# Flamingo block on one core: the routing weights of the first experts spread by pairs of 32-row products, the second bias as one product

## The chip, the core and the metric

The kernel runs on one core of a Trainium2 chip. The core has TensorE for matrix products (PE in the profile, with its weight loads as PEld), VectorE (DVE), ScalarE (ACT), GpSimd (POOL) and SyncE (SP), which here issues the DMAs. Each engine works through its own list of instructions in order; semaphores order the engines against each other. PE reads SBUF and writes PSUM, eight banks of 512 numbers in each of 128 partitions.

The metric is the device time of one execution in microseconds. A profile was taken of one execution; "span" is the time from its first instruction to its last.

## The reference

Four residual steps on x (32 batches of 128 rows of 128 numbers), each with a layer norm ahead and a gate tanh(g) behind:

```python
x = x + tanh(g_xattn[0]) * L0_xattn(layernorm(x), ctx, ...)     # one head
x = x + tanh(g_ffn[0])   * L0_ffn(layernorm(x), ...)            # 8 experts, the best 2 count
x = x + tanh(g_xattn[1]) * L1_xattn(layernorm(x), ctx, ...)     # 16 heads, key mask
x = x + tanh(g_ffn[1])   * L1_ffn(layernorm(x), ...)            # 8 experts + a shared one
```

The change lies in the second step:

```python
probs = softmax(input @ Wg)                      # 8 experts
top_vals, top_idx = top_k(probs, 2); top_vals /= sum(top_vals)
scores = sum(onehot(top_idx) * top_vals)         # per token: 8 weights, two not zero
h = relu(xm @ W1[e] + b1[e])                     # 256 hidden numbers
y = h @ W2[e] + b2[e]
out = sum over e of y * scores[e]
```

## The kernel before

The 32 batches are taken four at a time: eight groups of 512 tokens. The kernel has four stages, one for each step (in the code a, b, c and d), and each stage is a software pipeline over the groups, written once per engine. There is no scheduler: the order on an engine is the order in which its Python functions emit instructions. `pe_b`, `act_b`, `dve_b` and `pool_b` are the first experts. Their `step(a, m, t)` works on three groups: `m` is the group whose experts are computed, `a` the next one, whose routing weights are made ready, and `t` the one before, which is finished.

Products are in fp32r, each as three of them (`product3`, L414 to L416): an operand is split into a high and a low part, and high x high, high x low and low x high are summed in PSUM. All of them stream 512 columns.

For each expert `e` of group `m`, PE does
- `up`: two halves of the hidden layer, three products each, into the banks `Z[e % 2]` (`hidden_of`), and then the **spread**: one product of a selection matrix `sel0[:, e, :]` with `st`, which puts the weight of expert `e` for each token into all 128 partitions of the bank `SBC[e % 2]` (L957);
- `down` for the expert three places back (`LAG`): six products into `Y`. Ahead of the first expert of a group `Y` is begun with the second bias times the weights, one product with the high part of b2 and one with its low part (L965, L966).

ScalarE applies bias and relu (`relu`, L1023, two instructions) and later copies the high part of the scaled result (`act_high`, L901). VectorE multiplies by the spread weight (`scale`, L1083) and makes the low part (`dve_low`, L907). `scale` of an expert needs its relu and its spread; a spread needs its bank free, that is, the `scale` of two experts back (`xb.before(pe, xb.scaled, g, e, 2)`).

The weights come to `st` in three steps: VectorE places the eight high and the eight low parts of each token in columns 0 to 7 and 32 to 39 of `ss` (`dve_place`, L884 and L885), PE transposes the four tiles (`pe_place`, L890), ScalarE copies them to `st` (`act_place`, L895). So rows 0 to 7 of `st` hold high parts and rows 32 to 39 low parts, and `sel0` for expert `e` has ones in rows `e` and `32 + e`. The same `ss` and `st` serve the second experts, with the shared expert's gate in columns 8 and 40.

At three places PE waits for others: `y_back` (L916) turns the finished output of the group before and waits for ScalarE's `st` of the next group, as both use the bank MISC; `place` (L890) waits for VectorE's placing; and at the entry of the stage `hidden_of` of the first two experts of group 0 is done ahead, before `place` of group 0. At that time VectorE is still routing the first seven groups (`route.first`, `route.second`, `route.weights` in the last steps of `dve_a`), then copies the last logits (L409), and then begins `dve_b`.

The wait of `pe_b` before the change:

```python
pe.wait_ge(s_split, NG)
pe.wait_ge(ln1.lo_done, NG)
```

Of the kernel before, what the change touches and what calls it, by code (L numbers as in the profile page):

```python
# [23 lines left out]
F32 = mybir.dt.float32  # L24
# [8 lines left out]
P = 128  # L33
D = 128
NB = 32
TG = 4
# [5 lines left out]
E = 8  # L42
# [12 lines left out]
TAKEN = -3.0e38  # L55
KS = 3 * HQ * DH


# [96 lines left out]
def flamingo_kernel(nc, x, ctxT, mask, gates, ident_in, rank_in, weights, wq0, wk0, wv0T,  # L155
# [14 lines left out]
    def sem(name):  # L170
        return ctx.enter_context(nc.semaphore(name))

    with ctx:
# [8 lines left out]
        sc_h = sb("sc_h", [P, NB, E], F32R)  # L182
        sc_l = sb("sc_l", [P, NB, E], F32R)
# [49 lines left out]
        ss = sb("ss", [P, 2, TG, P])  # L233
# [611 lines left out]
        class ExpertPass:  # L845
# [34 lines left out]
            def dve_place(self, v, a):  # L880
                p = a.parity
                if not (a.i is None and a.c < 2):
                    v.wait_ge(self.st_ready, a.at(1, -1))
                v.tensor_copy(ss[:, p, :, 0:E], sc_h[:, a.tiles(), :].bitcast(F32))  # L884
                v.tensor_copy(ss[:, p, :, 32:32 + E], sc_l[:, a.tiles(), :].bitcast(F32)).then_inc(self.ss_ready, 1)  # L885

# [47 lines left out]

        c_prepare = {}

        def pe_b(pe):
            pe.wait_ge(s_split, NG)
            pe.wait_ge(ln1.lo_done, NG)

            def hidden_of(g, e):
# [8 lines left out]
            def up(g, e):  # L950
                q = e % 2
                if not (xb.first(g) and e < 2):
                    hidden_of(g, e)
                if e == 0:
                    pe.wait_ge(xb.st_done, g.at(1, 1))
                xb.before(pe, xb.scaled, g, e, 2)
                pe.matmul(SBC[q], sel0[:, e, :], st[:, g.parity, :], start=True, stop=True).then_inc(xb.bc_ready, 1)  # L957

            def down(g, e):
                q = e % 2  # L960
                if e == 0:
                    if not xb.first(g):
                        pe.wait_ge(xb.y_done, g.at(1, 0))

                    pe.matmul(Y, b2h, st[:, g.parity, :], start=True, stop=False)  # L965
                    pe.matmul(Y, b2l, st[:, g.parity, :], start=False, stop=False)  # L966
                xb.before(pe, xb.lo_done, g, e, 0)
                for c in range(HC):
                    ins = product3(pe, Y, w1s(w2h, e, c), w1s(w2l, e, c), Bb["hh"][:, q, c, :], Bb["hl"][:, q, c, :],
                                   start=False, stop=(e == E - 1 and c == HC - 1))  # L970
                ins.then_inc(xb.used, 1)
# [13 lines left out]
            def step(a, m, t):  # L985
                for e in range(E if m else LAG):
                    if m:
                        up(m, e)
                    if m and e == (4 if a else 5) and t:
                        y_back(a, m, t)  # L990
                    g, k = xb.prev(m, t, e, LAG)
                    if g:
                        down(g, k)
                    if m and not a and e in (0, 2):
                        c_prepare["pe"](pe, e // 2)
                    if m and e == 2 and a:
                        place(a)
                    if m and e == 7 and t:
                        ln2.pe_transpose(pe, t)
# [54 lines left out]
        def dve_b(v):  # L1054
# [20 lines left out]

            v.wait_ge(s_pool, 2)

            def scale(g, e):
# [644 lines left out]
        def dve_gate(v):  # L1723
# [5 lines left out]
                          sg_gate_h[:].bitcast(F32).unsqueeze(1).broadcast_to([P, 2 * TG, 1]))  # L1729
            v.tensor_copy(ss[:, :, :, 32 + E:33 + E].rearrange("p a b c -> p (a b) c"),  # L1730
                          sg_gate_l[:].bitcast(F32).unsqueeze(1).broadcast_to([P, 2 * TG, 1]))
# [192 lines left out]
```

## Time and profile before

| | |
|---|---|
| median of 3 runs (lowest to highest) | 712.69 us (711.29 to 715.35) |
| the profiled execution: span, the only time the page gives for it | 713.0 us |
| PE, matrix products | 636.3 us busy, 89% of the span |
| PEld, weight loads | 499.7 us, 70% |
| VectorE | 541.7 us, 76% |
| ScalarE | 428.6 us, 60% |
| GpSimd | 119.0 us, 17% |
| chain that ended last, by engine | PE 72%, DVE 15%, ACT 4%, issue 4% |

The stages follow each other: the first attention to about 119 us, the first experts to about 338, the second attention to about 552, the second experts to the end. PE's share of busy time is a mean over them. In the rows below a line of the timeline has the start in us, the length in us, the engine, the line of the kernel, the operation, the tiles written and read, and how many such instructions are merged; brackets say how long the engine was idle before, and what ended that. Products are pipelined: a row's length is the time of one product from start to end, and the next may start before that.

### The profile page before, as it was taken

How to read it: one execution, taken by the hardware profiler on the slowest of the kernel's cores; microseconds unless marked ns; L12 is line 12 of the kernel's file. 1: busy time of each engine (PE TensorE's matmuls, PEld its weight loads, DVE VectorE, ACT ScalarE, POOL GpSimd, SP SyncE). 2: the span in 40 equal slices, each digit the busy share in tenths (PEclk: the TensorE clock that was granted, in tenths of full speed). 3: DMA queues.
4: the chain of work that ended last, by engine and by line, in shares of the span. 5: the costliest groups of instructions: out<-in, count | busy, mean ns of one | idle time of the engine just before them, and what ended most of it. 6: DMA issues, size and time to landing. Idle time of an engine off the chain costs nothing.

```text
span 713.0 us, 12515 instructions
## 1 busy us (share of the span) xinstructions
PE 636.3 (89%) x4078; PEld 499.7 (70%) x4078; DVE 541.7 (76%) x1235; ACT 428.6 (60%) x667; POOL 119.0 (17%) x143
## 2 busy tenths in 40 slices
PE   4766876999999999998599999999997799999996
PEld 3655664778778778776477767777765667788884
DVE  1666566889889879877578787787787569988885
ACT  3353331877777777775277776776775265555553
POOL 4756440110000000000500222022022100000000
PEclk9697655999999999999699999999999699999999
DMA  4422000000000000010244223323400000000000
GB/s 157 122 90 83 32 11 0 1 0 1 2 0 0 0 0 0 0 53 29 70 106 129 81 73 106 101 69 87 118 2 1 0 1 8 24 16 15 15 16 29
DMA packets 23708, 29.38 MB, mean 41 GB/s; under 512 B 3313, under 2 KB 17522, under 8 KB 23666
## 3 DMA queue, kind: packets, MB, share of 16 engines
q1 hardware_dynamic: 23666, 28.84, 14.0%
q8 instruction: 23, 0.38, 0.2%
q14 instruction: 19, 0.16, 0.1%
HBM read 19.99 MB, written 8.85 MB: 40 GB/s over the span
## 4 chain that ended last, share of the span: by engine, by line
PE 72%; DVE 15%; ACT 4%; issue 4%; POOL 2%; DMA 1%; SPq 0%; DVEq 0%; POOLq 0%; ACTq 0%
PE psum L414 13%; PE psum L416 13%; PE psum L415 13%; PE psum L1290 5%; PE psum L1305 3%; DVE c_mx L1461 3%; PE psum L1280 2%; DVE c_sm L1467 2%; PE psum L362 2%; PE psum L557 2%; PE psum L1281 2%; PE psum L957 2%; PE psum L1636 2%; PE psum L576 1%; PE psum L1330 1%
## 5 line engine op out<-in xcount | busy, mean ns | idle before, releaser
L414 PE MATMUL psum<-xh,w_hi 128*128 (+1 forms) x248 | 102.6, 414 | 0.4 <-ACT b_hr L1023 0.4
L1402 ACT ACTIVATE c_pt<-psum 77x512 f32<-77x512 f32 x128 | 74.7, 586 | 46.9 <-PE psum L1290 46.9
L415 PE MATMUL psum<-xl,w_hi 128*128 (+1 forms) x248 | 99.1, 400 | 0.0
L416 PE MATMUL psum<-xh,w_lo 128*128 (+1 forms) x248 | 98.9, 399 | 0.0
L1023 ACT ACTIVATE b_hr<-psum,b1s 128x512 f32<-128x512 f32 x128 | 80.8, 685 | 15.6 <-PE psum L416 15.5
L907 DVE TENSOR_TENSOR b_hl<-b_hs,b_hh 128x1024 fp32r<-128x1024 f32 x64 | 78.2, 1221 | 15.5 <-ACT b_hh L901 15.5
L1083 DVE TENSOR_TENSOR b_hs<-b_hr,psum 128x1024 f32<-128x1024 f32 x64 | 77.8, 1215 | 14.6 <-ACT b_hr L1023 13.0
L901 ACT ACTIVATE b_hh<-b_hs 128x1024 fp32r<-128x1024 f32 x64 | 67.9, 1061 | 33.2 <-PE psum L416 33.1
L1290 PE MATMUL psum<-ident,c_pf 128*77 128x128 f32 x512 | 74.8, 283 | 0.3 <-ACT c_pt L1402 0.3
L1290 PEld LDWEIGHTS psum<-ident,c_pf 128*77 128x77 f32 x512 | 58.3, 150 | 14.7 <-issue 10.2
L1461 DVE TENSOR_REDUCE c_mx<-psum 128x8 f32<-128x616 f32 x64 | 50.9, 795 | 18.9 <-PE psum L1281 18.5
L1407 ACT ACTIVATE c_pf<-c_sm,zero_col,exp_scale 128x616 f32<-128x616 f32 x64 | 57.4, 896 | 11.9 <-DVE c_sm L1467 11.7
L1467 DVE TENSOR_TENSOR c_sm<-psum,c_mx 128x616 f32<-128x616 f32 x64 | 51.2, 800 | 6.5
L414 PEld LDWEIGHTS psum<-xh,w_hi 128*128 128x128 f32 x248 | 47.8, 193 | 11.0 <-ACT b_hr L1023 0.9
L416 PEld LDWEIGHTS psum<-xh,w_lo 128*128 128x128 f32 x248 | 47.2, 190 | 11.5
L415 PEld LDWEIGHTS psum<-xl,w_hi 128*128 128x128 f32 x248 | 47.6, 192 | 9.4
L1693 ACT ACTIVATE d_hr<-psum 128x512 f32<-128x512 f32 x56 | 33.5, 598 | 33.2 <-PE psum L416 33.0
L1280 PE MATMUL psum<-mask_bf,ident_bf 128*128 128x312 bf16 x128 | 39.4, 314 | 15.2 <-DVE c_sm L1467 12.8
L901 ACT ACTIVATE d_hh<-d_hs 128x512 fp32r<-128x512 f32 x56 | 35.4, 632 | 29.0 <-DVE d_hs L1748 17.5
L414 PE MATMUL psum<-b_hh,w_hi 128*128 128x512 f32 x128 | 51.1, 399 | 0.9 <-DVE b_hl L907 0.9
L416 PE MATMUL psum<-b_hh,w_lo 128*128 128x512 f32 x128 | 50.6, 396 | 0.0
L415 PE MATMUL psum<-b_hl,w_hi 128*128 128x512 f32 x128 | 50.4, 394 | 0.0
(208 smaller groups left out, 1251.2 us busy)
## 6 DMA issues: line engine op xcount, KB each, us to landing
w_hi<-c_q_spread SPq DMA_DIRECT2D x24, 256.0 KB
stage<-in_weights SPq DMA_DIRECT2D x8, 576.0 KB, 4.0
c_q_spread<-w_hi SPq DMA_DIRECT2D x7, 512.0 KB, 3.1
ctxg<-in_ctxT SPq DMA_DIRECT2D x16, 156.0 KB, 4.3
c_k_spread<-w_lo SPq DMA_DIRECT2D x8, 312.0 KB, 2.2
x_all<-in_x SPq DMA_DIRECT2D x8, 256.0 KB, 2.9
out_dram<-x_all SPq DMA_DIRECT2D x8, 256.0 KB, 2.3
c_kb<-c_k_spread SPq DMA_DIRECT2D x48, 39.0 KB
```

The costliest lines, as they stand in the source:

```text
L414: pe.matmul(o, wh, h, start=start, stop=False)
L415: pe.matmul(o, wh, l, start=False, stop=False)
L416: return pe.matmul(o, wl, h, start=False, stop=stop)
L901: a_.activation(*self.high(q), ACT.Copy).then_inc(self.hi_done, 1)
L907: v.tensor_tensor(o, i0, i1, ALU.subtract).then_inc(self.lo_done, 1)
L1023: ins = a_.activation(Bb["hr"][:, q, c, :], Z[q][c], ACT.Relu, bias=b1s[:, e, c:c + 1])
L1083: v.tensor_tensor(Bb["hs"][:, q, :, :], Bb["hr"][:, q, :, :], SBC[q].unsqueeze(1).broadcast_to([P, HC, GT]), ALU.mult).then_inc(xb.scaled, 1)
L1290: ins = pe.transpose(bank[2 + q % 2][0:S2, j * P:(j + 1) * P], pf1[:, h % 2, (q % 2) * HQ + j, :], ident[:])
L1402: a_.activation(pt[:, q % NC4, :], bank[2 + q % 2][0:S2, :], ACT.Copy).then_inc(pt_done, 1)
L1407: a_.activation(pf1[:, h % 2, :, :], sm1[:, h % 2, :, :], ACT.Exp, bias=zero_col[:, 0:1], scale=exp_scale[:, 0:1]).then_inc(s1_exp, 1)
L1461: v.tensor_reduce(mm, s, AX.X, ALU.max).then_inc(s1_max, 1)
L1467: v.tensor_tensor(sm1[:, h % 2, :, :].rearrange("p (k j) s -> p k j s", k=2), s, mm.unsqueeze(3).broadcast_to([P, 2, HQ, S2]), ALU.subtrac ...
```

## The change

Four things change together.

- **The layout.** Low parts are placed in columns 9 to 16 (`LO = E + 1`), and all sixteen are placed twice, from column 0 and from column 32. `st` then holds the weights in rows 0 to 16 and again in rows 32 to 48. `dve_place` keeps two copies, each of twice the width.
- **The spreads.** For an even expert `e`, `spread_two` does the spreads of `e` and `e + 1` one after the other: the first reads rows 0 to 31 of `sel0` and `st` into `SBC[0]`, the second rows 32 to 63 into `SBC[1]`. They stand behind `down` of that step, no longer behind `hidden_of`, and wait for the `scale` of the expert before (`e - 1`).
- **The bias.** VectorE once copies rows 32 to 63 of the low part of b2 over those rows of the high part. One product with `b2h` then sums high and low. `dve_b` begins with that copy, and `pe_b` waits for it (`b2_joined`) before anything else.
- `sel0`, `sel1` and `b2` are laid out for this on the host.

```diff
@@ -54,6 +54,7 @@
 MASK_FILL = -998244352.0
 TAKEN = -3.0e38
 KS = 3 * HQ * DH
+LO = E + 1
 
 
 class Group:
@@ -881,8 +882,10 @@
                 p = a.parity
                 if not (a.i is None and a.c < 2):
                     v.wait_ge(self.st_ready, a.at(1, -1))
-                v.tensor_copy(ss[:, p, :, 0:E], sc_h[:, a.tiles(), :].bitcast(F32))
-                v.tensor_copy(ss[:, p, :, 32:32 + E], sc_l[:, a.tiles(), :].bitcast(F32)).then_inc(self.ss_ready, 1)
+                for half, src in ((0, sc_h), (LO, sc_l)):
+                    o = ss[:, p, :, 0:64].rearrange("p b (r c) -> p b r c", r=2)[:, :, :, half:half + E]
+                    ins = v.tensor_copy(o, src[:, a.tiles(), :].bitcast(F32).unsqueeze(2).broadcast_to([P, TG, 2, E]))
+                ins.then_inc(self.ss_ready, 1)
 
             def pe_place(self, pe, a, misc):
                 pe.wait_ge(self.ss_ready, a.at(1, 1))
@@ -933,10 +936,12 @@
             return w[:, (e * HC + c) * P:(e * HC + c + 1) * P]
 
         c_prepare = {}
+        b2_joined = sem("b2_parts_joined")
 
         def pe_b(pe):
             pe.wait_ge(s_split, NG)
             pe.wait_ge(ln1.lo_done, NG)
+            pe.wait_ge(b2_joined, 1)
 
             def hidden_of(g, e):
                 q = e % 2
@@ -948,13 +953,17 @@
                 ins.then_inc(xb.z_ready, 1)
 
             def up(g, e):
-                q = e % 2
                 if not (xb.first(g) and e < 2):
                     hidden_of(g, e)
+
+            def spread_two(g, e):
                 if e == 0:
                     pe.wait_ge(xb.st_done, g.at(1, 1))
-                xb.before(pe, xb.scaled, g, e, 2)
-                pe.matmul(SBC[q], sel0[:, e, :], st[:, g.parity, :], start=True, stop=True).then_inc(xb.bc_ready, 1)
+                xb.before(pe, xb.scaled, g, e, 1)
+                for r in range(2):
+                    rows = slice(32 * r, 32 * r + 32)
+                    ins = pe.matmul(SBC[r], sel0[rows, e + r, :], st[rows, g.parity, :], start=True, stop=True)
+                ins.then_inc(xb.bc_ready, 2)
 
             def down(g, e):
                 q = e % 2
@@ -963,7 +972,6 @@
                         pe.wait_ge(xb.y_done, g.at(1, 0))
 
                     pe.matmul(Y, b2h, st[:, g.parity, :], start=True, stop=False)
-                    pe.matmul(Y, b2l, st[:, g.parity, :], start=False, stop=False)
                 xb.before(pe, xb.lo_done, g, e, 0)
                 for c in range(HC):
                     ins = product3(pe, Y, w1s(w2h, e, c), w1s(w2l, e, c), Bb["hh"][:, q, c, :], Bb["hl"][:, q, c, :],
@@ -991,6 +999,8 @@
                     g, k = xb.prev(m, t, e, LAG)
                     if g:
                         down(g, k)
+                    if m and e % 2 == 0:
+                        spread_two(m, e)
                     if m and not a and e in (0, 2):
                         c_prepare["pe"](pe, e // 2)
                     if m and e == 2 and a:
@@ -1074,6 +1084,7 @@
                     tail.split(v)
 
             v.wait_ge(s_pool, 2)
+            v.tensor_copy(b2h[32:64, :], b2l[32:64, :].bitcast(F32)).then_inc(b2_joined, 1)
 
             def scale(g, e):
                 q = e % 2
@@ -1727,7 +1738,7 @@
             v.wait_ge(xd.ss_chain, 2)
             v.tensor_copy(ss[:, :, :, E:E + 1].rearrange("p a b c -> p (a b) c"),
                           sg_gate_h[:].bitcast(F32).unsqueeze(1).broadcast_to([P, 2 * TG, 1]))
-            v.tensor_copy(ss[:, :, :, 32 + E:33 + E].rearrange("p a b c -> p (a b) c"),
+            v.tensor_copy(ss[:, :, :, LO + E:LO + E + 1].rearrange("p a b c -> p (a b) c"),
                           sg_gate_l[:].bitcast(F32).unsqueeze(1).broadcast_to([P, 2 * TG, 1]))
 
             xd.dve_place(v, Group(None, 0))
@@ -1879,8 +1890,8 @@
         return o
 
     b2 = z(P, D)
-    b2[0:E] = a["L0_ffn_b2"]
-    b2[32:32 + E] = a["L0_ffn_b2"]
+    for r in (0, LO, 32, 32 + LO):
+        b2[r:r + E] = a["L0_ffn_b2"]
     part = {
         "wg0": router(a["L0_ffn_Wg"]), "b2": b2,
         "w1": a["L0_ffn_W1"].transpose(1, 0, 2).reshape(D, -1),
@@ -1893,11 +1904,11 @@
 
     sel0, sel1 = z(P, E, P), z(P, FC, P)
     for e in range(E):
-        sel0[[e, 32 + e], e, :] = 1.0
+        sel0[[32 * (e % 2) + e, 32 * (e % 2) + LO + e], e, :] = 1.0
     for r in range(FC * P):
         e = r // F1
         if e <= E:
-            sel1[[e, 32 + e], r // P, r % P] = 1.0
+            sel1[[e, LO + e], r // P, r % P] = 1.0
     part["sel0"], part["sel1"] = sel0.reshape(P, -1), sel1.reshape(P, -1)
     rank = np.broadcast_to(np.arange(E, 0, -1).astype(np.float32)[None, :], (P, E))
```

The entry of the first experts. On PE, the turned logits of the last group (L403 before, L404 now) and the first hidden products (L414 and L415 before, L415 and L416 now; the diff shifts line numbers), before the change:

```order
L403 MATMUL psum<-ident,lt_s 128x128 [waits a_router_logits_t_copied]
L403 MATMUL psum<-ident,lt_s 128x128 x3
L414 MATMUL psum<-xh,w_hi 128x512 [waits a_keys_copied,a_values_copied,a_ln0_high_done,a_scores_shifted,a_ln1_low_done,weights_split]
L415 MATMUL psum<-xl,w_hi 128x512
L416 MATMUL psum<-xh,w_lo 128x512
```

and now:

```order
L404 MATMUL psum<-ident,lt_s 128x128 [waits a_router_logits_t_copied]
L404 MATMUL psum<-ident,lt_s 128x128 x3
L415 MATMUL psum<-xh,w_hi 128x512 [waits a_keys_copied,a_ln0_high_done,a_values_copied,b2_parts_joined,a_scores_shifted,a_ln1_low_done,weights_split]
L416 MATMUL psum<-xl,w_hi 128x512
L417 MATMUL psum<-xh,w_lo 128x512
```

The products are the same; the first of them has one more wait, `b2_parts_joined`. The other side of that wait is on VectorE, at the end of the routing chain. Before:

```order
L827 TENSOR_SCALAR stage<-stage,tg 128x224 [waits routing_chain]
L828 CAST sc_h<-stage 128x224 [waits routing_chain]
L830 TENSOR_TENSOR sc_l<-stage,sc_h 128x224 [waits routing_chain]
L409 COPY logits<-psum 128x32 [waits a_router_logits_ready,routing_done]
L884 COPY ss<-sc_h 128x4x8 [waits pool_chain]
L885 COPY ss<-sc_l 128x4x8
L1083 TENSOR_TENSOR b_hs<-b_hr,psum 128x1024 [waits b_spread_ready,b_hidden_read]
```

and now:

```order
L828 TENSOR_SCALAR stage<-stage,tg 128x224 [waits routing_chain]
L829 CAST sc_h<-stage 128x224 [waits routing_chain]
L831 TENSOR_TENSOR sc_l<-stage,sc_h 128x224 [waits routing_chain]
L410 COPY logits<-psum 128x32 [waits a_router_logits_ready,routing_done]
L1087 CAST w_hi<-w_lo 32x128 [waits pool_chain]
L887 COPY ss<-sc_h 128x4x2x8
L887 COPY ss<-sc_l 128x4x2x8
L1094 TENSOR_TENSOR b_hs<-b_hr,psum 128x1024 [waits b_spread_ready,b_hidden_read]
```

The copy that signals `b2_parts_joined` (L1087) comes behind the whole routing chain and the last logits, and ahead of the placing.

A step of the repeated part on PE, the third expert of a group (`e` = 2): its spread, the six products of `down`, and `place`. Before:

```order
L957 MATMUL psum<-st,w_hi 128x512 [waits b_hidden_scaled]
L414 MATMUL psum<-b_hh,w_hi 128x512 [waits b_hidden_low]
L415 MATMUL psum<-b_hl,w_hi 128x512
L416 MATMUL psum<-b_hh,w_lo 128x512
L414 MATMUL psum<-b_hh,w_hi 128x512
L415 MATMUL psum<-b_hl,w_hi 128x512
L416 MATMUL psum<-b_hh,w_lo 128x512
L888 REGISTER_ALU
L890 MATMUL psum<-ident,ss 128x128 [waits b_weights_placed]
```

and now:

```order
L415 MATMUL psum<-b_hh,w_hi 128x512 [waits b_hidden_low]
L416 MATMUL psum<-b_hl,w_hi 128x512
L417 MATMUL psum<-b_hh,w_lo 128x512
L415 MATMUL psum<-b_hh,w_hi 128x512
L416 MATMUL psum<-b_hl,w_hi 128x512
L417 MATMUL psum<-b_hh,w_lo 128x512
L875 REGISTER_ALU
L965 MATMUL psum<-st,w_hi 128x512 [waits b_hidden_scaled]
L965 MATMUL psum<-st,w_hi 128x512
L891 REGISTER_ALU
L893 MATMUL psum<-ident,ss 128x128 [waits b_weights_placed]
```

The two spreads (L965 now) stand side by side behind `down`; only the first waits. The next step, an odd one, has none.

## Rows read from the trace of the kernel before

**Rows 1.** Stretches: the entry, and one middle group; busy us by engine, granted clock.

```profile
core 0: us, PE busy (x) PEld busy (x) DVE busy (x) ACT busy (x) POOL busy (x), PEclk, DMA share, GB/s
92.00:122.50 30.50, 22.24 (x76) 16.91 (x77) 20.45 (x73) 6.11 (x12) 7.76 (x8) 0.50 0.00 1
196.15:222.39 26.24, 26.17 (x120) 21.02 (x118) 22.51 (x35) 19.96 (x27) 1.42 (x3) 1.00 0.00 0
```

**Rows 2.** Timeline of PE in a middle group: start, length, engine, line, tiles.

```profile
207.49 0.40 PE L957 MATMUL psum<-st,w_hi 128*128 128x512 f32 x1
207.72 0.39 PE L965 MATMUL psum<-st,w_hi 128*128 128x512 f32 x1
```

**Rows 3.** Lines L957 and L966: count, shortest/median/longest in ns, first and last start.

```profile
L957 PE MATMUL psum<-st,w_hi x64: 388/397/496, 125.2 to 327.3; 128*128 128x512 f32 x64
L966 PE MATMUL psum<-st,w_lo x8: 387/389/401, 130.4 to 314.8; 128*128 128x512 f32 x8
```

**Rows 4.** Timeline of PE, then of PEld, around value products in column groups.

```profile
400.11 0.40 PE L416 MATMUL psum<-xh,w_lo 128*128 128x512 f32 x1
400.44 0.63 PE L1305 MATMUL psum<-c_pt,c_v 77*18 77x128 f32 x16
401.00 0.66 PE L1290 MATMUL psum<-ident,c_pf 128*77 128x128 f32 x4
...
400.43 0.35 PEld L1305 LDWEIGHTS psum<-c_pt,c_v 77*18 77x18 f32 x16 [0.36 <-issue]
```

**Rows 5.** Timeline of PE around the product of one row, L480.

```profile
118.27 0.79 PE L480 MATMUL psum<-bo,ones_row 1*128 1x128 f32 x2
119.00 1.11 PE L403 MATMUL psum<-ident,lt_s 128*128 128x128 f32 x4
```

**Rows 6.** Timeline of PE: a product that starts after a stall, and its follower.

```profile
126.34 0.50 PE L414 MATMUL psum<-xh,w_hi 128*128 128x512 f32 x1 [0.42 <-ACT b_hr L1023]
126.67 0.39 PE L415 MATMUL psum<-xl,w_hi 128*128 128x512 f32 x1
```

**Rows 7.** Timeline at the entry of the first experts: PE, then VectorE.

```profile
119.76 0.78 PE L414 MATMUL psum<-xh,w_hi 128*128 128x512 f32 x1
...
122.47 0.42 PE L414 MATMUL psum<-xh,w_hi 128*128 128x512 f32 x1
...
123.89 0.60 PE L890 MATMUL psum<-ident,ss 128*128 128x128 f32 x4
...
122.77 0.19 DVE L409 COPY logits<-psum 128x32 f32<-128x32 f32 x1
122.88 0.17 DVE L884 COPY ss<-sc_h 128x32 f32<-128x32 f32 x1
```

**Rows 8.** Timeline, first group: spread of expert 2, then scale of expert 1.

```profile
127.84 0.39 PE L957 MATMUL psum<-st,w_hi 128*128 128x512 f32 x1
...
128.06 1.22 DVE L1083 TENSOR_TENSOR b_hs<-b_hr,psum 128x1024 f32<-128x1024 f32 x1
```

**Rows 9.** Timeline of a middle group at the return of the output: PE, ScalarE.

```profile
209.34 0.39 PE L416 MATMUL psum<-b_hh,w_lo 128*128 128x512 f32 x1
...
211.43 0.66 PE L916 MATMUL psum<-ident,b_y 128*128 128x128 f32 x4
...
209.83 1.06 ACT L901 ACTIVATE b_hh<-b_hs 128x1024 fp32r<-128x1024 f32 x1 [0.87 <-PE psum L416]
210.79 0.58 ACT L895 ACTIVATE st<-psum 128x512 fp32r<-128x512 f32 x1
```

**Rows 10.** Waits from 115 to 330 us: who for whom, total us, times, longest.

```profile
PEld psum L916 <- ACT st L895: 3.0, 6, 0.5
```

**Rows 11.** Timeline of PE at the end of the first experts.

```profile
337.81 0.63 PE L916 MATMUL psum<-ident,b_y 128*128 128x128 f32 x4 [0.78 <-ACT b_y L911]
```

**Rows 12.** Timeline of a middle group: scale of expert 5, product before expert 6's pair.

```profile
217.81 1.19 DVE L1083 TENSOR_TENSOR b_hs<-b_hr,psum 128x1024 f32<-128x1024 f32 x1
...
219.13 0.40 PE L416 MATMUL psum<-b_hh,w_lo 128*128 128x512 f32 x1
```

## The prediction, made before the changed kernel ran

> **What bounds the kernel now.** I read the page's busy times first: TensorE (PE) is the busiest engine. That is a mean over four stages, so I then cut the span into stretches [rows 1]. One group of the first experts takes 26.24 us, and PE is busy for 26.17 of them at the full clock (granted 1.00, the 2.4 GHz level), VectorE for 22.51, ScalarE for 19.96. In this stage PE is the limit, and the others have 3.7 and 6.3 us per group to spare. Next, PE's timeline inside a group: a 512-column product is drawn about 0.39 us long, but its follower starts 0.23 us after it [rows 2]. So a slot costs 0.23 us, and 0.16 us of each product lies under the next. The 64 spreads (L957) and the 8 second bias products (L966) are such slots [rows 3]. Last I read the places where the changed lines meet other engines: the entry of the stage [rows 7], the return of the output, y_back [rows 9, 10], and the end of the stage, where PE waits for the copy of its own last sum [rows 11]. What the stage loses or gains there goes on to the end of the kernel one for one.
>
> **The pairs of spreads.** 64 spreads over 128 rows become 32 pairs of 32-row products, each pair behind the `down` of an even expert. If both halves ran at once and nothing else happened, a pair would be one slot, and each would save 0.23 us. But the products on both sides use all 128 rows, so each pair changes the form in which PE is used, twice. The trace has such changes. The value products of the second attention (L1305, 18 columns each, in four column groups) follow a 512-column product: it starts at 400.11, they start at 400.44, 0.33 us later, not 0.23 [rows 4]. Their first weight load starts with them, after 0.36 us in which the loading side stood idle for no wait that the profile shows; in the dense stretch the load runs ahead under the product before it. On leaving, L1290 starts at 401.00, 0.07 us before the sixteenth ends (400.44 + 0.63 = 401.07). The one product of few rows, L480 with a single one, behaves alike: it ends at 119.06 and its follower starts at 119.00 [rows 5]. So after a change the next product starts 0.07 us before the end of the last, not 0.16: 0.10 us lost. And it still has to wait for its weights: a product that begins with its load, after a stall, has its follower 0.33 us behind it (126.34 to 126.67), not 0.23 [rows 6]: another 0.10. One change costs 0.20, two 0.40. A pair is then 0.40 + 0.23 = 0.63 us if the second product runs wholly beside the first, and 0.73 if it first waits 0.10 for its own weights. Before, two slots took 0.46. The pair costs 0.17 to 0.27 us more; I take 0.22, the middle, as no row shows two row groups loading. Over 32 pairs: +7.0 us (+5.4 to +8.6).
> On this the Trainium skill (TensorEngine Tiling (Array Packing), Key Properties) says that changing the tiling mode, not just the tile, drains TensorE. The rows above agree, and extend it by a price.
>
> **The bias.** Eight slots go, one per group: 8 x 0.23 = -1.9 us.
>
> **The return of the output.** In the six middle groups y_back (L916) already comes late: its weight load waits six times for the routing copy [rows 10]. ScalarE must wait for the `down` two places ahead (its last product starts at 209.34), then runs L901 from 209.83 and the routing copy L895 from 210.79 for 0.58, and L916 starts at 211.43 [rows 9]. Its place, eight slots behind the product at 209.34, was 211.20. That chain doesn't move, while the spread that stood in front of L916 does: the slot becomes 210.97, the stall 0.46 instead of 0.23. +0.23 in six groups: +1.4 us. It is the one place where a removed slot is simply handed to the next wait.
>
> **The new wait at the entry.** PE now waits for `b2_joined` before the first twelve hidden products. They have run from 119.76 to 123.89, beside VectorE's routing chain, and only the transposes L890 need that chain [rows 7]. The signal comes from a copy (32 x 128) that VectorE does behind L409, which starts at 122.77 and takes 0.19; with 0.2 for the copy (L884's 128 x 32 took 0.17) PE starts at about 123.2. Queued behind the wait on PE are these twelve, the transposes, then ScalarE's copy of the weights, its first relus and so VectorE's first scale: everything. The clock is granted at 0.50 up to 122.5 [rows 1], so the first six products took 2.71 us (119.76 to 122.47) and the other six 1.42. Twelve as they ran take 4.1 us, all twelve at the first pace 5.4: L890 at 127.3 or 128.6 instead of 123.89, +3.4 or +4.7. PE now idles for 3 us in front of them, so I take +4.0; if the clock stays low through the next steps too, +5.5.
>
> **A new wait inside the first group.** A pair needs both spread banks free, so the pair of experts 2 and 3 waits for the scale of expert 1, where a single spread waited for that of expert 0. In the first group the spread of expert 2 started at 127.84, while the scale of expert 1 ran from 128.06 for 1.22 us [rows 8]: the pair would start at 129.3, 1.45 us later. The wait covers the first change of form, so I count +1.2. In later groups the tightest is the pair of experts 6 and 7: the scale of 5 ended at 219.00, and the slot that becomes the pair's, one behind the product at 219.13, was 219.36 [rows 12]. That leaves 0.36 us, and the added cost of the pairs ahead only widens it: 0.
>
> **What I cost at nothing.** An even expert's scale starts after its `down`, some 1.4 us later; its result is needed three steps on, and VectorE's 3.7 idle us per group cover it. Each placing copy writes 64 numbers per row, not 32, 32 copies of 0.17; in both expert stages VectorE has idle time around them, and uncovered they would cost under 1 us each stage. The stages after this one run the same instructions.
>
> **Sum.** 7.0 - 1.9 + 1.4 + 4.0 + 1.2 = +11.7 us on a span of 713.0. The page gives no other time for that execution; the span is 0.3 us above the median of the three runs, 712.69, so the predicted time is 724.4 us. With the ends of the pair (+5.4, +8.6) and of the entry (+3.4, +5.5): 722 to 728.
>
> **Rivals.**
> *Changes of form cost nothing for row groups; not slower.* Then a pair is one slot of 0.23 in place of two: 32 x -0.23 = -7.4. The entry, the first group and y_back stay (+4.0, +1.4, +1.4), and the slack before the fourth pair is used up, as that pair comes 0.23 us sooner and the scale of 5 some 0.3 later, behind a scale of 4 that waits for its own pair: 0.53 against 0.36, or 0.17 in six groups (1.0): -7.4 - 1.9 + 4.0 + 1.4 + 1.4 + 1.0 = -1.5, 711.2 us. It decides where a change costs about 0.07 us or less instead of 0.20. For it: L480 is one case, at half clock, and L1305 uses column groups. Against it: both show the same 0.07, on the way in and out. The Trainium skill (TensorE: Matmul & The Clock Gate, Part 3: Packing small matmuls) says that products in different row groups start about 4 ns apart and that weights for another row group load beside a running product; by it alone the pairs would give back nearly the 7.4 us just counted. No row here shows two row groups.
> *The halves don't overlap; slower still.* Then the second half is a slot of its own: 0.40 + 0.46 = 0.86 a pair, +0.40 over before, 12.8 instead of 7.0: 730.2 us. For it: both read the same tile and no row shows such a pair. Against it: the sixteen value products take 0.63 us together, so PE does run groups side by side.
> *The early wait is hidden; still slower.* If PE had nothing to lose there, because the chain from the routing to the first scale set the pace, the sum would lose 4.0: 720.4 us. Against it: L890 started straight behind the last hidden product, so these were the last to end. I give it little.
>
> **How the numbers follow.** Forecast (722 to 728): 0.66. Halves apart (728 to 732): 0.12. Free changes (707 to 715): 0.15. Entry hidden, or changes at half price (715 to 722): 0.07. The range 716.5 to 731 leaves out the free changes and the far end of the second rival, under 2 in 10. About 0.5%, 3.6 us, is what a measurement of this kernel can tell from no change: slower by more (above 716.3) 0.82, the forecast, the halves apart and 0.04 of the last case; within it 0.15, free changes for 0.12 and cheap ones for 0.03; faster by more 0.03, free changes with a hidden entry (711.2 - 4.0 = 707).
>
> **What would show it.** In the changed profile: the two products of a pair start within 0.1 us of each other; the product before them ends about 0.07 us after they start; loads with idle time ahead of them for no shown wait, twice per pair; groups of about 27.1 us (26.24 + 4 x 0.22 - 0.23 + 0.23) with PE still the limit; L916's successor waiting 0.46 us; the first hidden product at 123.2 and the first transposes near 128. I am wrong if a pair's neighbours keep their 0.23 us, if the pair's products start 0.23 us apart, or if the first hidden products start before the routing chain ends.

## The result and the profile after

The changed kernel takes 726.53 us (median of six runs, 722.98 to 729.32) against 713.75 us for the kernel before in the same comparison (six runs, 711.29 to 716.48): ratio 1.0171, interval 1.0139 to 1.0204, slower by 12.8 us. The profiled execution has a span of 721.2 us and a time of 722.98 us; it was the quickest of the six. Of the executions behind the table further down, two of the pairs over all rows fell into a slower state (754.0 us at a granted clock of 0.80, and 1205.95 us) and are left out of its ratio.

Where did the time come from? Three views of the changed kernel answer to the rows of before. The lines have moved by a few numbers: L965 in the listings below is the spread, L415 to L417 are the three parts of a split product, L919 is y_back, L893 the transposes of the placed weights, L898 the routing copy, L1094 the scale.

First the stretches, as in [rows 1]: the entry of the stage, and one middle group from y_back to y_back.

```profile
117.10:128.16 11.06, 7.76 (x23) 5.88 (x22) 3.49 (x13) 0.57 (x2) 0.00 (x0) 0.50 0.00 0
204.20:231.02 26.82, 26.54 (x119) 19.73 (x118) 22.51 (x35) 19.95 (x28) 1.42 (x3) 1.00 0.00 0
```

The group takes 26.82 us instead of 26.24. PE is still the limit at the full clock; VectorE and ScalarE have not moved. At the entry the clock is granted at 0.50 (the 1.2 GHz level) up to 128.16, 11 us behind the one-row product; before, it had risen at 122.5, 4.2 us behind it.

Next the pair inside a group: the timeline of PE, then of its loading side, and the view of the line with the length of each load and product (shortest/median/longest, in ns).

```profile
199.16 0.40 PE L417 MATMUL psum<-b_hh,w_lo 128*128 128x512 f32 x1
199.50 0.49 PE L965 MATMUL psum<-st,w_hi 32*128 32x512 f32 x2
199.92 0.50 PE L415 MATMUL psum<-xh,w_hi 128*128 x1
200.25 0.39 PE L416 MATMUL psum<-xl,w_hi 128*128 x1
...
199.49 0.18 PEld L965 LDWEIGHTS psum<-st,w_hi 32*128 32x128 f32 x2 [0.37 <-DVE b_hs L1094]
199.91 0.19 PEld L415 LDWEIGHTS psum<-xh,w_hi 128*128 128x128 f32 x1 [0.24 <-issue]
```

```profile
L965 PEld LDWEIGHTS psum<-st,w_hi x64: 181/181/182, 129.1 to 334.2; 32*128 32x128 f32 x64
L965 PE MATMUL psum<-st,w_hi x64: 488/489/500, 129.1 to 334.2; 32*128 32x512 f32 x64
```

Two products, each 0.489 us long, lie together within 0.49 us: the halves run side by side, and so do their two loads (0.181 us each, 0.18 together). The cost lies around them. From 199.16 to 200.25 PE goes through the product before, the pair and the product behind: 1.09 us. Two of these are ordinary slots of 0.23, 0.47 together, so the pair costs 0.62 us. The two full spreads that it replaces took 0.46 [rows 2].

Then the places where PE meets other engines: the entry [rows 7], the first group [rows 8] and y_back [rows 9], as timelines of PE, VectorE and ScalarE.

```profile
122.24 0.77 PE L415 MATMUL psum<-xh,w_hi 128*128 128x512 f32 x1 [3.30 <-issue]
...
127.07 0.63 PE L417 MATMUL psum<-xh,w_lo 128*128 128x512 f32 x1
127.50 0.93 PE L893 MATMUL psum<-ident,ss 128*128 128x128 f32 x4
...
131.53 0.39 PE L417 MATMUL psum<-xh,w_lo 128*128 128x512 f32 x1
133.30 0.50 PE L965 MATMUL psum<-st,w_hi 32*128 32x512 f32 x2 [1.38 <-DVE b_hs L1094]
...
217.44 0.40 PE L417 MATMUL psum<-xh,w_lo 128*128 x1
218.13 0.66 PE L919 MATMUL psum<-ident,b_y 128*128 128x128 f32 x4 [0.28 <-ACT st L898]
```

```profile
121.60 0.19 DVE L410 COPY logits<-psum 128x32 f32<-128x32 f32 x1
121.82 0.22 DVE L1087 CAST w_hi<-w_lo 32x128 fp32r<-32x128 f32 x1
...
132.03 1.22 DVE L1094 TENSOR_TENSOR b_hs<-b_hr,psum 128x1024 f32<-128x1024 f32 x1
```

PE stands idle for 3.30 us until VectorE has written the second part of the bias (L1087, ended 122.04). The row shows "issue", that is no releaser; the first experiment shows that it is this wait. Then all twelve hidden products run at the low pace, 122.24 to 127.50. The second pair of the first group comes at 133.30 instead of 131.76 (0.23 behind the product at 131.53): it waits for the scale of expert 1, which began at 132.03. And y_back starts 0.69 us behind the product ahead of it, 0.46 later than its slot.

For what follows I call "the stage" the time from the start of the one-row product (L480 before, L481 now) to the first mask product of the second attention, and "the entry" its first part, up to the transposes of the placed weights. By profile: stage 227.86 us before and 237.45 after, +9.59, of it +4.77 at the entry (5.63 to 10.40), +1.95 from there to the first y_back, +0.58 in each of the five stretches from one y_back to the next, and nothing in the last group. The work ahead of the stage was 1.17 us shorter in this execution and the work behind it 0.24, so the spans differ by 8.2.

### The profile page after: what moved, and what is told of

It reads as the page before. It is cut to its first block, busy times and chain, and to the rows that moved or that the text cites. A ratio compares the mean times of both kernels' runs of the same rounds, so it can differ in the third digit from the quotient of the medians.

```text
span 721.2 us, 12494 instructions
## 1 busy us (share of the span) xinstructions
PE 638.1 (88%) x4070; PEld 489.1 (68%) x4070; DVE 542.1 (75%) x1236; ACT 428.6 (59%) x667; POOL 119.1 (17%) x143
## 4 chain that ended last, share of the span: by engine, by line
PE 71%; DVE 15%; issue 5%; ACT 4%; POOL 3%; DMA 0%; DVEq 0%; SPq 0%; POOLq 0%; ACTq 0%
PE psum L415 13%; PE psum L417 13%; PE psum L416 13%; PE psum L1301 5%; PE psum L1316 3%; DVE c_mx L1472 3%; DVE c_sm L1478 3%; PE psum L363 2%; PE psum L1291 2%; PE psum L558 2%; PE psum L1292 2%; PE psum L1647 2%; PE psum L965 2%; PE psum L919 1%; PE psum L577 1%
## 5 line engine op out<-in xcount | busy, mean ns | idle before, releaser
L415 PE MATMUL psum<-xh,w_hi 128*128 (+1 forms) x248 | 104.9, 423 | 4.0 <-issue 3.3
L1094 DVE TENSOR_TENSOR b_hs<-b_hr,psum 128x1024 f32<-128x1024 f32 x64 | 77.9, 1217 | 35.3 <-ACT b_hr L1033 17.1
L417 PE MATMUL psum<-xh,w_lo 128*128 (+1 forms) x248 | 99.3, 401 | 0.0
L416 PE MATMUL psum<-xl,w_hi 128*128 (+1 forms) x248 | 99.0, 399 | 0.0
L1301 PEld LDWEIGHTS psum<-ident,c_pf 128*77 128x77 f32 x512 | 58.0, 149 | 14.6 <-issue 10.1
L415 PEld LDWEIGHTS psum<-xh,w_hi 128*128 128x128 f32 x248 | 47.6, 192 | 18.6 <-issue 8.7
L417 PEld LDWEIGHTS psum<-xh,w_lo 128*128 128x128 f32 x248 | 47.4, 191 | 11.5
L416 PEld LDWEIGHTS psum<-xl,w_hi 128*128 128x128 f32 x248 | 47.7, 192 | 8.5
L1291 PE MATMUL psum<-mask_bf,ident_bf 128*128 128x312 bf16 x128 | 39.1, 312 | 14.8 <-DVE c_sm L1478 12.8
L415 PE MATMUL psum<-b_hh,w_hi 128*128 128x512 f32 x128 | 51.2, 400 | 0.9 <-DVE b_hl L910 0.9
L417 PE MATMUL psum<-b_hh,w_lo 128*128 128x512 f32 x128 | 50.5, 395 | 0.0
L416 PE MATMUL psum<-b_hl,w_hi 128*128 128x512 f32 x128 | 50.4, 394 | 0.0
```

The costliest lines, as they stand in the source:

```text
L415: pe.matmul(o, wh, h, start=start, stop=False)
L416: pe.matmul(o, wh, l, start=False, stop=False)
L417: return pe.matmul(o, wl, h, start=False, stop=stop)
L1094: v.tensor_tensor(Bb["hs"][:, q, :, :], Bb["hr"][:, q, :, :], SBC[q].unsqueeze(1).broadcast_to([P, HC, GT]), ALU.mult).then_inc(xb.scaled, 1)
L1301: ins = pe.transpose(bank[2 + q % 2][0:S2, j * P:(j + 1) * P], pf1[:, h % 2, (q % 2) * HQ + j, :], ident[:])
```

## Experiments

The rival theories of the pair were: the changes of form between 128-row and 32-row products cost the time; the 32-row products are dear in themselves; the pair's new waits cost it. Of the entry: the wait with its low clock costs 4.8 us and is worth its full amount; or the chain of the other engines would have set the end anyway. The table collects what the profile of each run showed; the sections give what was expected. Ratios are to the kernel before on the same chip. For the pairs over all rows, the ratio is of the first run and the profile of a second run of the same kernel.

| kernel | entry | middle group | stage | ratio of times (interval) |
|---|---|---|---|---|
| before | 5.63 | 26.24 | 227.86 | |
| after | 10.40 | 26.82 | 237.45 | 1.0171 (1.0139, 1.0204) |
| late wait | 5.64 | 26.82 | 232.38 | 1.0045 (1.0013, 1.0078) |
| pairs over all rows | 10.40 | 26.47 | 235.10 | 1.0079 (1.0049, 1.0110) |
| bias alone | 5.63 | 26.03 | 226.41 | 0.9999 (0.9973, 1.0024) |
| 32 rows, one by one | 10.39 | 28.85 | 251.67 | 1.0318 (1.0262, 1.0374) |
| changed, copy first | 10.40 | 26.31 | 234.40 | 1.0098 (1.0065, 1.0132) |
| bias alone, copy first | 5.59 | 25.73 | 224.57 | 0.9953 (0.9928, 0.9978) |
| before, copy first | 5.61 | 25.97 | 226.12 | 1.0006 (0.9985, 1.0028) |
| 64 rows | 10.39 | 27.75 | 244.24 | one run, 731.68 us beside 712.65 |
| pairs twice | 10.41 | 27.75 | 244.23 | one run, 731.61 us beside 712.65 |

### The wait moved to where its data is read

```diff
 def pe_b(pe):
...
-    pe.wait_ge(b2_joined, 1)
...
 def down(g, e):
...
+        if xb.first(g):
+            pe.wait_ge(b2_joined, 1)
         pe.matmul(Y, b2h, st[:, g.parity, :], start=True, stop=False)
```

> The changed kernel, with PE's wait for the joined bias moved from the entry of the stage to the first bias product, where it is needed. Measured on the stage's stretch (start of the one-row product to the first mask product of the second attention; 227.86 us before, 237.45 changed). My theory: the wait alone costs the 4.8 us by which the first transposes came later (4.89 to... 9.67 behind the last weights' transposes), so the stretch falls to about 232.7 and the time by 4.8 us. Rival 1: the twelve early products are hidden anyway and the later entry is a matter of the clock's phase in that one execution; then the stretch stays within 1.5 us of 237.4. Rival 2: the early products come back, but VectorE's scales in the first group still set the pace; then less than 2 us comes back.

Measured: the entry is 5.64 us again and the stage 5.07 shorter, with the middle group unchanged. PE's timeline, from the one-row product on:

```profile
123.35 0.79 PE L481 MATMUL psum<-bo,ones_row 1*128 1x128 f32 x2
...
124.84 0.78 PE L415 MATMUL psum<-xh,w_hi 128*128 128x512 f32 x1
...
127.55 0.43 PE L415 MATMUL psum<-xh,w_hi 128*128 128x512 f32 x1
...
128.99 0.60 PE L893 MATMUL psum<-ident,ss 128*128 128x128 f32 x4
```

The first six hidden products take 2.71 us, the other six 1.44, as before [rows 7]. So the wait costs what it moves (+4.77 at the entry) and 0.3 more behind it, since the transposes too ran at the low clock (0.93 us for four, here 0.60). Nothing else would have set the end: the rival that hides it falls. Nor is it a chance of one execution: all six profiled kernels with the early wait have an entry of 10.39 to 10.41 us, all five without it 5.59 to 5.64. In device time 717.89 us stood beside 715.76, a ratio of 1.0045 (1.0013 to 1.0078): what is left of the change, the pairs and their waits less the bias, still makes the kernel a little slower.

### The pairs over all 128 rows

```diff
-    rows = slice(32 * r, 32 * r + 32)
+    rows = slice(0, P)
```

> The changed kernel, with both products of each pair over all 128 rows instead of 32 (same places, same waits, same result): no change of form, but no overlap. My theory: a pair with two changes of form takes 0.62 us of PE, two full products 0.46; 32 pairs give back 5.1 us: stretch 237.45 to about 232.3, time -5 us. Rival 1: the loss of the pairs comes from their new place and wait (behind `down`, for the scale of the expert before), not from the form; then nothing comes back (stretch 237 +- 1). Rival 2: the overlap is worth more than the changes cost; then it gets slower, up to +7.4 us.

> Again the changed kernel with both products of a pair over all 128 rows, for its profile at the full clock. My theory: a pair takes 0.46 us instead of 0.62; a middle group 26.82 to about 26.2 us, stretch 237.45 to about 232.3. Rival 1 (the place and the wait cost, not the form): group and stretch stay at 26.8 and 237. Rival 2 (the overlap is worth more): up to 27.7 and 245.

PE's timeline of the second run, the pair of experts 0 and 1, then that of 6 and 7 ahead of it:

```profile
204.52 0.40 PE L417 MATMUL psum<-b_hh,w_lo 128*128 128x512 f32 x1
204.76 0.63 PE L965 MATMUL psum<-st,w_hi 128*128 128x512 f32 x2
205.22 0.39 PE L415 MATMUL psum<-xh,w_hi 128*128 x1
205.45 0.39 PE L416 MATMUL psum<-xl,w_hi 128*128 x1
...
197.81 0.40 PE L417 MATMUL psum<-b_hh,w_lo 128*128 128x512 f32 x1
198.16 0.73 PE L965 MATMUL psum<-st,w_hi 128*128 128x512 f32 x2
198.72 0.40 PE L415 MATMUL psum<-xh,w_hi 128*128 x1
198.96 0.39 PE L416 MATMUL psum<-xl,w_hi 128*128 x1
```

With the same order and the same waits, but one form throughout, a pair costs 0.46 us: 204.52 to 205.45 is 0.93, less two slots. So the 0.16 us per pair goes with the 32-row form and not with the order or the waits. But the group came out at 26.47 instead of the 26.2 that I expected. One pair per group, that of experts 6 and 7 at 198.16, costs 0.68 (197.81 to 198.96, less two slots), 0.22 more than the others. Its second bank is free only after the scale of expert 5. With 32 rows this wait lies under the change of form (in the changed kernel the row at 199.49, the same pair, has its load wait 0.37 us for L1094); without it the wait shows. So doing without the changes of form gave back 0.35 us per group, not the 0.62 of four pairs.

### The bias alone

The joined bias and its layout with the late wait, and one full spread per expert in its old place:

```diff
+def spread_one(g, e):
+    q = e % 2
+    rows = slice(0, P)
...
+    xb.before(pe, xb.scaled, g, e, 2)
+    pe.matmul(SBC[q], sel0[rows, e, :], st[rows, g.parity, :], start=True, stop=True).then_inc(xb.bc_ready, 1)
...
     up(m, e)
+    spread_one(m, e)
...
-    if m and e % 2 == 0:
-        spread_two(m, e)
```

> Of the change only the layout, the joined bias and its copy, with the late wait; the spreads are single products over 128 rows in their old places. My theory: eight slots of 0.23 less than before and nothing lost: stretch 226.0 us against 227.86, time -1.9 us against the kernel before. Rival: wider placing copies and the bias copy delay something, or a later wait takes the slot; then the stretch is 227.5 or more.

Measured: 26.03 us a group, 0.21 less than before, within 0.02 us of the forecast. The stage is 1.45 shorter, not 1.9: up to the first y_back, where two of the eight slots lie, only 0.19 us came. This is the one part of the change that gives something. The time didn't show it (ratio 0.9999); the copy-first runs come back to that.

### 32 rows, one by one

The same `spread_one` with `rows = slice(32 * q, 32 * q + 32)`, and the early wait as in the changed kernel.

> The changed kernel, but each spread alone, as a 32-row product in its old place: 64 times into the other form and back instead of 32. My theory: each costs 0.62 us instead of 0.62 for two: 32 x 0.62 = +20.0 us on PE; the spread ahead of the return of the output takes up the 0.46 us stall in six groups (-2.8) and the first group's wait of about 1.4 goes: stretch 237.45 to about 253 us, +16 us. Rival: the price belongs to the pair (two row groups at once), and a single 32-row product costs one slot of 0.23; then 64 x 0.23 - 32 x 0.62 = -5 us, stretch about 231.

Measured: 28.85 us a group. PE's timeline around one of the spreads:

```profile
199.79 0.39 PE L417 MATMUL psum<-xh,w_lo 128*128 x1
200.11 0.49 PE L965 MATMUL psum<-st,w_hi 32*128 32x512 f32 x1
200.53 0.50 PE L415 MATMUL psum<-b_hh,w_hi 128*128 128x512 f32 x1
200.87 0.39 PE L416 MATMUL psum<-b_hl,w_hi 128*128 128x512 f32 x1
```

One 32-row product between full ones costs 0.61 us (1.08 less two slots), as much as the pair of the changed kernel. So the second half of a pair is free. Eight singles instead of four pairs are four more of these, 2.44 us a group; 2.03 came, as the single ahead of y_back covers the 0.46 us stall there. The stage grew by 14.2 us over the changed kernel; about 16 was expected, with that cover already counted. Part of the difference lies at the end of the stage, where PE waits for VectorE (L341, the normalised rows). That wait shrank by 0.65 us and took in what two singles cost over one pair (0.60). The first row is of the changed kernel, the second of this one:

```profile
339.18 0.66 PE L363 MATMUL psum<-ident,xn 128*128 128x128 f32 x4 [1.56 <-DVE xn L341]
```

```profile
354.95 0.66 PE L363 MATMUL psum<-ident,xn 128*128 128x128 f32 x4 [0.91 <-DVE xn L341]
```

The rest of it, about 1 us, is not traced to a row.

### 64 rows, and the pairs twice

```diff
-    rows = slice(32 * r, 32 * r + 32)
+    rows = slice(0, 64)
```

> Both products of a pair read rows 0 to 63 of the same tiles (rows 40 to 63 hold zeros), everything else as in the changed kernel. Theory (any product of fewer than 128 rows is another form, and two of the same rows cannot run side by side): a pair costs two changes, 0.40 us, and two slots, 0.46, so 0.86 instead of 0.62: the middle group goes from 26.82 to about 27.8 us and the stage from 237.45 to about 245. Rival (64 rows are no change of form, only 32 are): a pair costs two slots, as with all 128 rows: the middle group 26.47, the stage 235.1.

```diff
-    for r in range(2):
+    for r in (0, 1, 0, 1):
```

> Each pair of 32-row products is issued twice in a row (rows 0 to 31, 32 to 63, and both again), four products between the same two changes. Theory (0.40 us of a pair's 0.62 is paid once, by the neighbours, and two halves side by side are one slot of 0.23): 0.85 us for the four, the middle group 26.82 + 4 x 0.23 = 27.7 us, the stage 237.45 + 32 x 0.23 = 244.8. Rival (the 0.62 is a cost of the 32-row products themselves, not of the changes around them): the four cost twice as much, 1.24, the middle group 29.3 and the stage 257. Rival (within the form the halves queue behind one another): 0.40 + 3 or 4 slots, 1.1 to 1.3, the middle group 28.7 or more.

PE's timelines around one pair, of the 64-row kernel and of the doubled pairs:

```profile
203.50 0.40 PE L417 MATMUL psum<-b_hh,w_lo 128*128 128x512 f32 x1
203.84 0.73 PE L965 MATMUL psum<-st,w_hi 64*128 64x512 f32 x2
204.49 0.50 PE L415 MATMUL psum<-xh,w_hi 128*128 x1
204.83 0.40 PE L416 MATMUL psum<-xl,w_hi 128*128 x1
```

```profile
203.37 0.40 PE L417 MATMUL psum<-b_hh,w_lo 128*128 128x512 f32 x1
203.70 0.73 PE L965 MATMUL psum<-st,w_hi 32*128 32x512 f32 x4
204.36 0.50 PE L415 MATMUL psum<-xh,w_hi 128*128 x1
204.70 0.39 PE L416 MATMUL psum<-xl,w_hi 128*128 x1
```

Both cost 0.86 us by the same count (1.33 less two slots), both groups 27.75, as the theory said. Two products on the same 64 rows queue: two changes and two slots. Four 32-row products also are two changes and two slots. So in every stretch measured here (one, two or four products of 32 rows, two of 64) the 0.40 us is paid once, and two 32-row halves on different rows share a slot. Four full spreads would be 0.93 us: two packed products side by side lose against full ones, four in a row gain 0.07.

### ScalarE's routing copy ahead of its high part

This tests the return of the output, and whether there is a better kernel.

```diff
+    if e == 3 and a:
+        xb.act_place(a_, a, MISC)
...
     g, k = xb.prev(m, t, e)
     if g:
         xb.act_high(a_, g, k)
...
-    if e == 3 and a:
-        xb.act_place(a_, a, MISC)
```

> The changed kernel, with ScalarE's copy of the next group's weights (L898) ahead of its high copy in the same step, so that the return of the output no longer waits for it. My theory: the stall ahead of the return is 0.46 us in the changed kernel, in six groups; it goes: a middle group 26.82 to 26.36 us, stretch 237.45 to 234.7, time -2.8 us. Rival: the wait is only handed on, as ScalarE's high copy and VectorE's low part come 0.6 us later and the `down` three steps on waits for them; then the group stays above 26.7.

> Joined bias with the late wait and single spreads over 128 rows (as in the run with the bias alone, stretch 226.41), and ScalarE's copy of the next weights ahead of its high copy. My theory: the 0.23 us stall ahead of the return of the output goes in six groups: a middle group 26.03 to 25.80 us, stretch about 225.0, 2.8 us under the kernel before (227.86). Rival: PE without that stall runs into VectorE (22.5 of 26 us busy) at the scale of expert 5 or 6; then the group stays at 26.0.

> The kernel before, with only ScalarE's copy of the next weights moved ahead of its high copy. My theory: the stall ahead of the return of the output, 0.23 us in six groups, goes: a middle group 26.24 to 26.01 us, stretch 227.86 to 226.5, time -1.4 us. Rival as in the run before: it turns up elsewhere and the group stays at 26.2.

Measured: 26.31, 25.73 and 25.97 us a group, that is 0.51, 0.30 and 0.27 less than the kernel each was built on. PE's timeline of the changed kernel with the copy first, then ScalarE's:

```profile
220.53 0.40 PE L417 MATMUL psum<-xh,w_lo 128*128 x1
220.77 0.60 PE L919 MATMUL psum<-ident,b_y 128*128 128x128 f32 x4
...
219.09 0.60 ACT L898 ACTIVATE st<-psum 128x512 fp32r<-128x512 f32 x1
219.61 1.06 ACT L904 ACTIVATE b_hh<-b_hs 128x1024 fp32r<-128x1024 f32 x1
```

y_back follows in its slot, 0.24 us behind the product ahead. The gain is 0.46 in the changed kernel and 0.23 in the other two, the stalls that the prediction set down for y_back, plus 0.04 to 0.07, about the 0.06 by which four transposes that don't start from a stall are shorter (0.60 us, not 0.66). The bias alone with the copy first is a little faster than the kernel before, 712.38 us beside 716.07, ratio 0.9953 (0.9928 to 0.9978), and so than the changed kernel (1.0171).

Why did the bias alone, and the copy first alone, show nothing in time with stages 1.45 and 1.74 us shorter? In their profiles the work behind the stage took 368.97 us each, against 366.6 to 367.1 in the other kernels. Two stretches there, as in [rows 1], first of "before, copy first", then of "bias alone, copy first". One lies 183.0 us behind the first mask product, the other from 7 to 3 us before the end:

```profile
525.98:531.98 6.00, 6.00 (x60) 4.80 (x59) 4.12 (x11) 3.00 (x6) 0.00 (x0) 0.72 0.01 3
...
704.95:708.95 4.00, 2.55 (x7) 1.36 (x7) 0.64 (x1) 0.60 (x1) 0.00 (x0) 0.50 0.23 65
```

```profile
526.58:532.58 6.00, 5.91 (x70) 4.92 (x71) 5.33 (x14) 4.41 (x8) 0.00 (x0) 1.00 0.01 3
...
703.50:707.50 4.00, 1.60 (x7) 0.90 (x7) 1.34 (x3) 0.67 (x2) 0.00 (x0) 0.92 0.22 66
```

The program there is the same, the granted clock is not: 0.72 against 1.00 in the middle of the second attention (60 products in 6 us instead of 70), 0.50 against 0.92 near the end. By the starts of the same products, counted from the first mask product, "before, copy first" is 0.7 us ahead of before up to the first place, 0.9 behind it from there on, and 1.9 behind at the last product; the profile of the bias alone shows nearly the same (0.8, 0.8 and 1.9), at clocks of 0.72 and 0.50 too. That accounts for nearly all of the 2.1 us in these two executions. Why the clock fell at the first place in these two and in no other profile stays open, as does whether all their runs have it; near the end it differs elsewhere too (0.63 in the changed kernel).

## Why the prediction was right, and where it was not

The direction, the mechanism and the range held: 724.4 us was forecast, 716.5 to 731, and 726.53 came. But the sum of +11.7 stands against +9.59 in the stage itself, so some of its terms were mis-sized, and the difference in time, +12.8, is not all in the stage.

- *What bounds the stage.* Right: PE is busy 26.54 of 26.82 us, with the others as before.
- *The pairs, mechanism.* Right. A change of form costs time on the way in and out; the pairs over all rows lose the cost, the doubled pairs pay it once. The free changes of the first rival fall, and so do the halves apart of the second: four halves took two slots. On this the Trainium skill (TensorEngine Tiling (Array Packing), Key Properties) says that a change of tiling mode drains TensorE; the runs agree, with 0.20 us for each change here.
- *The pairs, size.* This step failed: "I take 0.22, the middle, as no row shows two row groups loading". Measured: 0.62 a pair, so 0.16 over before, just under the lower bound of 0.17. The second half's load runs wholly beside the first (0.18 us for both), so there is no extra 0.10. Over 32 pairs that is +5.1 instead of +7.0. The Trainium skill (TensorE: Matmul & The Clock Gate, Part 3: Packing small matmuls) says that weights for another row group load beside the work of the first; the loads in the trace agree. By this sentence I should have taken the lower end.
- *The pairs, how many count.* The sum took all 32 and one y_back in each of six groups. In the last group nothing came through (30.90 us before, 30.86 after): PE waits there for VectorE in the preparation of the second attention, and that wait shrank:

```profile
305.31 0.79 PE L1255 MATMUL psum<-ctxg,wk 128*128 128x312 f32 x2 [0.56 <-DVE xl L375]
```

```profile
314.12 0.79 PE L1266 MATMUL psum<-ctxg,wk 128*128 128x312 f32 x2 [0.22 <-DVE xl L376]
```

  The first of these two timelines is of before, the second of after. 0.34 us of the last group's 0.4 (four pairs less the bias) went into it. I had treated the stage as PE-bound to its end, and this step failed too.
- *The bias.* Right in its size per group, 0.21 us alone against 0.23 forecast; of the 1.9 us counted for eight groups, 1.45 came in the stage.
- *The return of the output.* Right to the hundredth: a stall of 0.46, and moving the copy took it back.
- *The entry.* Mis-sized: +4.77 instead of +4.0, inside its bounds. The first hidden product started 5.13 us behind the one-row product, 1.49 before: +3.64, forecast +3.44. The rest is the clock: "I take +4.0" put the pace between the two levels, but all twelve products ran at the low one, 5.26 us instead of 4.13. The engine had stood idle for 3.30 us ahead of them. The 0.3 us that the late wait gave back behind the entry, in the transposes, was in no term.
- *The first group.* Right: the pair was 1.54 us late, forecast 1.45.
- *What is left.* The pairs (-1.9), the last group (-0.4) and the entry (+0.8) take 1.5 us off the sum, the bias (+0.45) and the transposes (+0.3) add some 0.7 again. That is 0.8 of the 2.1 us by which the sum lies above the stage; the other 1.3 us is not traced to a term.
- *The span and the time.* The sum was set on a span of 713.0 with the median 0.3 us from it. In each of the eleven profiled runs made since, the time is 1.8 us above the span (722.98 and 721.2 for the changed kernel), so the profiled execution of before was probably one of some 714.8 us, not 713 (an estimate). And executions differ by more than that outside the stage: over the profiles here the one-row product starts anywhere from 116.64 to 123.35 us, ahead of anything the change touches, and the work behind the stage varies by 2.3 us, for the most part through the clock. The interval of the ratio, 9.9 to 14.6 us, begins just above the stage's 9.59; what the other 3.2 us of the 12.8 are, no profile here shows. In the other kernels with a ratio, the difference in time lies within about 2.2 us of that in the stage, on either side. So it is in part luck that the forecast lay within 2.1 us of the time: it had 2.1 us too much in the stage, left out the 3.2 us, and stood on 712.69 us where before took 713.75 in the comparison.

## What to carry to other kernels

Small products that are packed onto parts of PE pay only if enough of them stand together: here a stretch of 32-row products between 128-row ones cost 0.40 us once, so two of them lost 0.16 us against full products, and four gained 0.07. Put a new wait where its data is first read and not at the head of a stage: the same wait cost 5.1 us at the head and left the entry as it was (5.64 us) at the other place. Before removing a slot on the limiting engine, look at the next wait behind it (here y_back, six times, and the last group): a freed slot that runs into a wait is given back, and the gain comes from moving what is waited for.

## What the runs showed of the hardware

- A single product of 32 rows between products of 128 rows cost 0.61 us, the same as two on different row groups, 0.62; two products of 64 rows on the same rows cost 0.86, the same as four of 32.
- Two weight loads of 32 rows in different row groups took 0.18 us together, as one alone (0.181).
- After 3.3 idle us, twelve full products in a row were all granted 0.50 of the clock, 5.26 us long, and the rise came at 128.16; with the same twelve started 1.49 us behind the one-row product it came after six.
- The same part of the program had 0.72 or 1.00 of the clock at the same place of the second attention in different kernels' executions. With the clock near the end (0.50 or 0.92), 2.1 us hung on it, more than the change under study in two of the experiments.
